# First loads of a stage requested in the preceding one, last stores awaited in the next one, and scores first in the slots of the cross stage: a decoder layer of five stages on one core

## What was changed

- Objects made ahead of the stages (`SelfAhead`, `OutputAhead`, `CrossAhead`) lay out the first buffers of a stage from the start of the memory, and hold the semaphores of their loads; the stage itself takes that range as one tensor. The preceding stage's SyncE program requests these loads in its last slots, sequence or tile, once the buffers that lie there are dead.
- `LateStores` holds semaphores of the last stores; a stage no longer waits for them at its end, and the next stage's SyncE program does, before its further loads.
- Projections: the first transposes wait for one identity matrix and not for both. The key/value weights of self-attention are split in place.
- Cross stage: scores are issued first in a slot; the 24 passes of a half stand in a range of 13 slots and not 15 (one slot in eight is left out), the second half begins 16 slots after the first and not 17, what follows a half comes one slot earlier, and ScalarE takes the turned result one slot earlier. The output weights are requested in the odd slots from 17 on and not in the even ones from 0 on, the second v at slot 20, x at slots 50 and 60. One more piece of the feed-forward weights is requested at slot 512.

```diff
+class LateStores:
+    def __init__(self, sem):
+        self.rows_stored = [sem(f"a_stored{i}") for i in range(2)]
+        self.scale_stored = [sem(f"i_scale_stored{i}") for i in range(2)]
+        self.blocks_stored = sem("i_stored")
+        self.att_stored = Signal(sem, "s_att_stored", dma=True)
+        self.kv_stored = Signal(sem, "s_kv_stored", per=2, dma=True)
+        self.query_stored = Signal(sem, "c_out_stored", per=2, dma=True)
+    def wait_projections(self, sp, blocks):
+        for i in range(2):
+            sp.wait_ge(self.rows_stored[i], 16 * (3 * TILES // 2))
+            sp.wait_ge(self.scale_stored[i], 16 * len(range(i, blocks, 2)))
+        sp.wait_ge(self.blocks_stored, 16 * blocks)
...
+class SelfAhead:
...
+    def load_first(self, sp):
+        at = At(0, 0)
+        sp.dma_start(self.ident[:, :], self.consts["ident"]).then_inc(self.ident_in, 16)
+        for n in range(2):
+            sp.dma_start(self.qkv0[:, n, :], self.qkv[n][0:S, :]).then_inc(self.qk_loaded[at], 16)
+        sp.dma_start(self.craw[:, :, :], self.ctxT[0, :, :, :]).then_inc(self.ctx_loaded[at], 16)
+    def load_weights(self, sp):
+        self.split.load(sp)
+    def load_rest(self, sp):
+        sp.dma_start(self.bias_sb[:, :, :], self.bias).then_inc(self.fixed_in, 16)
+        sp.dma_start(self.qkv0[:, 2, :], self.qkv[2][0:S, :]).then_inc(self.v_loaded[At(0, 0)], 16)
...
+class OutputAhead:
...
+    def load_first(self, sp):
+        self.load_att(sp, At(0, 0))
+        self.split.load(sp, 0, KC)
+        self.load_x(sp, At(0, 0))
+        self.load_att(sp, At(0, 1))
...
+class CrossAhead:
...
+    def load_first(self, sp):
+        sp.dma_start(self.mask_in[:, 0:S2], self.mask).then_inc(self.fixed_in, 16)
+        self.load_k(sp, 0)
+        self.load_q(sp, 0)
+        sp.dma_start(self.ident[:, :], self.consts["ident"]).then_inc(self.fixed_in, 16)
+        sp.dma_start(self.ident16[:, :], self.consts["ident16"]).then_inc(self.fixed_in, 16)
+        self.load_k(sp, 1)
+        self.load_q(sp, 1)
+        self.load_v(sp, 0)
...
@@ projections_block @@
+                if g == SLOTS - 3:
+                    sp.wait_ge(multiplied, 2 * TILES)
+                    sp.wait_ge(stored[0], 16 * (NORMED // 2 + 1))
+                    following.load_first(sp)
+                if g == SLOTS - 2:
+                    following.load_weights(sp)
+                if g == SLOTS - 1:
+                    following.load_rest(sp)
             store(SLOTS - 1)
-            for i in range(2):
-                sp.wait_ge(stored[i], 16 * (SLOTS // 2))
...
-            integers.finish(act)
...
-            pe.wait_ge(fixed_in, 32)
+            pe.wait_ge(ident_in, 16)
             transpose(0)
             for g in range(SLOTS):
+                if g == 1:
+                    pe.wait_ge(ident16_in, 16)
...
@@ self_attention_block @@
-            load_ctx(At(0, 0))
-            sp.dma_start(ident[:, :], consts["ident"]).then_inc(ident_in, 16)
-            load_qk(At(0, 0))
-            split.load(sp)
-            sp.dma_start(bias_sb[:, :, :], bias).then_inc(fixed_in, 16)
-            load_v(At(0, 0))
+            late.wait_projections(sp, blocks)
             load_qk(At(0, 1))
...
+                if last:
+                    sp.wait_ge(mixed_done[part_of(at - 1, GROUPS, GROUPS - 1)], mixed_done.count(part_of(at - 1, GROUPS, GROUPS - 1)))
+                    sp.wait_ge(kv_done[part_of(at - 1, KV_ITEMS, KV_ITEMS - 1)], kv_done.count(part_of(at - 1, KV_ITEMS, KV_ITEMS - 1)))
+                    sp.wait_ge(att_stored[at - 2], att_stored.count(at - 2))
+                    following.load_first(sp)
...
-            for at in (end - 1, end):
-                sp.wait_ge(att_stored[at], att_stored.count(at))
-                sp.wait_ge(kv_stored[at], kv_stored.count(at))
...
@@ output_block @@
-            load_att(At(0, 0))
-            split.load(sp, 0, KC)
-            load_x(At(0, 0))
-            load_att(At(0, 1))
             load_x(At(0, 1))
             split.load(sp, KC)
+            late.wait_self(sp)
...
+                if last:
+                    sp.wait_ge(out_stored[at - 3], out_stored.count(at - 3))
+                    following.load_first(sp)
...
-                sp.wait_ge(out_stored[At(TILES // 2 - 1, i)], out_stored.count(At(TILES // 2 - 1, i)))
...
@@ fused_cross_block @@
-    HALF_AT = 17
+    HALF_AT = 16
...
-    pass_slots = [[o for o in range(HALF_AT * half, HALF_AT * half + 15) if (begin[0] + o - MIX_AT) % QUARTER] for half in range(2)]
+    pass_slots = [[o for o in range(HALF_AT * half, HALF_AT * half + 13) if (begin[0] + o - MIX_AT) % QUARTER] for half in range(2)]
...
-            load_k(0)
-            load_q(0)
...
-            load_v(0)
-            load_v(1)
-            load_x(0)
-            load_x(1)
+            late.wait_queries(sp)
             for s in SLOTS:
-                if s % 2 == 0 and s // 2 < 2 * KC:
-                    split.load(sp, s // 2, s // 2 + 1)
...
+                if s % 2 == 1 and s // 2 - 8 in range(2 * KC):
+                    split.load(sp, s // 2 - 8, s // 2 - 7)
+                if s == 20:
+                    ahead.load_v(sp, 1)
+                if s in (50, 60):
+                    load_x((s - 50) // 10)
...
+                if s == HEADS:
+                    sp.wait_ge(scored, HEADS)
+                    ffn.load_late(sp, 1, 2)
                 if s == HEADS + 19:
                     sp.wait_ge(mixed_done, HEADS // QUARTER)
-                    ffn.load_late(sp)
+                    ffn.load_late(sp, 2, CHUNKS)
...
-                    t = tile_at(s, 52 + half)
+                    t = tile_at(s, 51 + half)
                     if t is not None:
                         take_turned(t, half)
...
-                    t = tile_at(s, 15 + HALF_AT * half)
+                    t = tile_at(s, 14 + HALF_AT * half)
                     if t is not None:
                         add(t, half)
...
             for s in SLOTS:
+                if s + LEAD < HEADS:
+                    scores(s + LEAD)
                 for half in range(2):
                     for step in range(PASSES):
                         t = tile_at(s, pass_slots[half][step * len(pass_slots[half]) // PASSES])
                         if t is not None:
                             project(t, half, step)
-                if s + LEAD < HEADS:
-                    scores(s + LEAD)
```

More of the change, by code:

```diff
@@ L193, in job @@
     def job(self, dram, high, raw, rest, pieces=1):
+        width = dram.shape[1] // pieces
         for k in range(KC):
             for piece in range(pieces):
-                cols = slice(piece * D // pieces, (piece + 1) * D // pieces)
+                cols = slice(piece * width, (piece + 1) * width)
                 self.loaded.append(self.sem(f"{self.name}_loaded{len(self.chunks)}"))
@@ L261, in root, with wait_self, wait_queries, __init__ @@
         act.activation(mv[:, 2:3], mv[:, 1:2], ACT.Sqrt, bias=eps[:, 0:1]).then_inc(self.std_done[at], 1)
+class LateStores:
[11 more added lines that the diff above has]
+        sp.wait_ge(self.blocks_stored, 16 * blocks)
+    def wait_self(self, sp):
+        for i in range(2):
+            at = At(B // 2 - 1, i)
+            sp.wait_ge(self.att_stored[at], self.att_stored.count(at))
+            sp.wait_ge(self.kv_stored[at], self.kv_stored.count(at))
+    def wait_queries(self, sp):
+        for i in range(2):
+            at = At(TILES // 2 - 1, i)
+            sp.wait_ge(self.query_stored[at], self.query_stored.count(at))
 class Integers:
-    def __init__(self, mem, psum, sem, kinds, items, round_up, ident):
+    def __init__(self, mem, psum, sem, late, kinds, items, round_up, ident):
         self.kinds, self.items, self.round_up, self.ident = kinds, items, round_up, ident
@@ L379, in store, with __init__ @@
             act.dma_start(kind["dst"](row), self.result[:, 0:kind["wide"] * kind["blocks"], :].rearrange("p k n -> p (k n)")).then_inc(self.stored, 16)
[L381 to L384 removed]
 def flat(t):
     return t[:, :, :].rearrange("p a n -> p (a n)")
[L391 removed]
+class SelfAhead:
+    def __init__(self, nc, sem, qkv, bias, ctxT, wkvT, consts):
+        self.qkv, self.bias, self.ctxT, self.consts = qkv, bias, ctxT, consts
+        with ExitStack() as given_up:
+            mem, _ = memory(nc, given_up)
+            self.ident = mem("s_ident", [P, P], F32)
+            self.bias_sb = mem("s_bias", [S, H, S], F32)
+            self.kv_raw, self.kv_rest = raw_and_rest(nc, given_up, "kv_w", [P, KC, 2 * KV])
+            self.qkv0 = mem("s_qkv0", [S, 3, D], F32)
+            self.craw = mem("s_ctx", [P, KC, S2P], F32)
+            self.cp = [mem(f"s_ctx_parts{i}", [P, 2, KC, S2P], F32R) for i in range(2)]
+            self.kv_high = mem("kv_w_high", [P, KC, 2 * KV], F32R)
+        self.size = 4 * (P + H * S + 2 * KC * 2 * KV + 3 * D + 5 * KC * S2P)
+        self.split = WeightSplitInPlace(sem, "kv_w")
```

(113 more changed lines are left out.)

208 lines of the change are left out of this document (75 added, 133 removed).

## The program it belongs to

```python
x = x + _L0_attn_ref(_layernorm(x), w_qkv, q_ln_w, q_ln_b, k_ln_w, k_ln_b, w_out)
#   qkv = clip(x @ w_qkv.T, -8, 8); q, k normalized; scores + ALiBi bias, causal softmax, @ v, @ w_out.T
x = x + _L0_xattn_ref(_layernorm(x), ctx_4096, ctx_4096, w_q, w_k, w_v, w_out, mask)
#   32 query heads over 8 key/value groups, masked softmax over 375 context rows, @ w_out.T
x = x + _L0_ffn_ref(_layernorm(x), w_gate, w_up, w_down)
#   qlinear(h, w) = fake_quant(h, -1) @ fake_quant(w, 1).T;  qlinear(silu(gate) * up, w_down)
```

## The kernel as it stood

| | |
|---|---|
| time, median of 3 runs | 2536.7 us (2526.53 to 2545.21) |
| the profiled execution: its time, its span | 2519.38 us, 2517.6 us |
| mean granted TensorE clock | 0.970 |
| busy: TensorE, its weight loads | 2313.5 us (92%), 1763.2 us (70%) |
| busy: VectorE, ScalarE, GpSimd | 1483.7 us (59%), 1181.5 us (47%), 903.4 us (36%) |
| moved by DMA | 350.69 MB, mean 139 GB/s |

### Its profile

One profiled execution on the slowest core, in us unless ns is written; L12 is line 12 of the kernel. 1 busy time (PEld: TensorE's weight loads), 2 busy tenths in 40 slices (PEclk: granted clock), 3 DMA queues, 4 the chain that ended last, 5 costly groups with the idle time before them and its releaser, 6 DMA issues. The chain is left out here.

```text
span 2517.6 us, 43017 instructions
## 1 busy us (share of the span) xinstructions
PE 2313.5 (92%) x15596; PEld 1763.2 (70%) x15596; DVE 1483.7 (59%) x3724; ACT 1181.5 (47%) x3107; POOL 903.4 (36%) x918
## 2 busy tenths in 40 slices
PE   5999999887999999969999779999899968999998
PEld 4888778766888888858888557777687744444444
DVE  5876775435566565553233168878887735555554
ACT  3443434434555565641111178888888832222221
POOL 2666662112333433300110156555655502222221
PEclk9999999998999999989999979999999989999999
DMA  4768978866444444263443383444534264111110
GB/s 179 241 202 216 222 217 217 224 165 211 146 149 153 155 155 146 85 244 101 108 125 93 87 189 95 110 122 113 163 94 128 79 232 161 42 42 43 42 43 34
DMA packets 149809, 350.69 MB, mean 139 GB/s; under 512 B 35344, under 2 KB 83216, under 8 KB 146416
## 3 DMA queue, kind: packets, MB, share of 16 engines
q1 hardware_dynamic: 134032, 315.41, 41.9%
q0 software_dynamic: 3968, 14.68, 2.7%
q10 hardware_dynamic: 11600, 17.86, 2.7%
HBM read 235.04 MB, written 112.86 MB: 138 GB/s over the span
## 5 line engine op out<-in xcount | busy, mean ns | idle before, releaser
L1575 ACT ACTIVATE x_prob<-x_prob,x_least 112x375 f32<-112x375 f32 x512 | 309.5, 606 | 81.6 <-DVE x_least L1656 78.9
L1656 DVE CUSTOM_DVE_ANT_0 x_prob<-x_score,x_hide 112x375 f32<-112x375 f32 x512 | 275.6, 544 | 93.4 <-issue 92.9
L138 PE MATMUL a_acc<-a_w_high,a_x_high 128*128 128x512 f32 x672 | 270.7, 403 | 14.5 <-POOL a_x_rest L561 8.1
L1782 PEld LDWEIGHTS x_turned_p<-x_ident,x_prob 112*125 112x125 f32 x1536 | 243.4, 193 | 53.3 <-POOL x_prob L1638 16.1
L1782 PE MATMUL x_turned_p<-x_ident,x_prob 112*125 112x112 f32 x1536 | 254.4, 275 | 24.2 <-ACT x_xqT L1604 11.5
L140 PE MATMUL a_acc<-a_w_high,a_x_rest 128*128 128x512 f32 x672 | 265.9, 396 | 0.0
L801 ACT ACTIVATE s_prob<-s_biased,s_least 112x112 f32<-112x112 f32 x512 | 193.1, 379 | 155.0 <-DVE s_least L908 152.7
L139 PE MATMUL a_acc<-a_w_rest,a_x_high 128*128 128x512 f32 x672 | 265.3, 395 | 0.0
L866 POOL TENSOR_TENSOR s_scaled<-s_prob,s_inverse 112x448 f32<-112x448 f32 x128 | 136.4, 1066 | 311.8 <-PE s_turned_p L991 253.4
L2059 POOL TENSOR_TENSOR f_h<-f_gated,f_upped 128x512 f32<-128x512 f32 x84 | 98.9, 1177 | 366.9 <-ACT f_gated L2041 365.5
L1638 POOL TENSOR_SCALAR x_prob<-x_prob,x_inverse 112x375 f32<-112x375 f32 x384 | 221.5, 594 | 0.0
(11 more groups left out here) (174 smaller groups left out, 5884.4 us busy)
## 6 DMA issues: line engine op xcount, KB each, us to landing
s_ctx<-in_ctxT SPq DMA_DIRECT2D x16, 1504.0 KB, 6.6
i_raw<-in_w_inner SPq DMA_DIRECT2D x22, 1024.0 KB, 10.9
x_q<-cross_q SPq DMA_DIRECT2D x96, 224.0 KB, 5.1
x_k<-cross_kT SPq DMA_DIRECT2D x96, 188.0 KB, 3.4
a_xin<-x_T SPq DMA_DIRECT2D x28, 512.0 KB, 7.6
cross_kT<-s_k2T SPq DMA_DIRECT2D x16, 752.0 KB
ffn_gate_up<-i_result ACTq DMA_DIRECT2D x22, 512.0 KB, 7.0
i_raw<-in_w_down SPq DMA_DIRECT2D x8, 1408.0 KB, 16.5
```

What stands on the lines that cost most here:

```text
L138: pe.matmul(out, a[0], b[0], start=first, stop=False)
L1575: act.activation(tile, tile, ACT.Exp, bias=least[u % RING][:, j:j + 1], scale=-1.0, accum_out=total[u % RING][:, j:j + 1]).then_inc(exp_do ...
L1656: dve.tensor_tensor_reduce(out=prob[u % RING][:, j, :], in0=score[h % SCORES][0:S, 0:S2], in1=hide[:, :], scale=-SCALE, scalar=-NEG, op0=A ...
L1782: ins = pe.transpose(turned_p[bank][0:SC, c, 0:S], prob[u % RING][:, j, c * SC:(c + 1) * SC], ident[0:S, 0:S])
```

## On the chip

The edit saved 2.9% of the run time.

The changed kernel took 2466.56 us (median of 4 runs, 2460.64 to 2470.58) against 2540.95 us for the kernel before on the same chip (median of 4, 2526.53 to 2546.54): a ratio of 0.9714, with a 95% interval of 0.9666 to 0.9761. That is 73 us less by the ratio; the forecast was 52 us less. The level moves between occasions by some 20 us for both kernels, so what follows compares ratios, and stretches of traces.

What follows compares the result with a forecast made beforehand. TensorE was taken to set the pace inside stages, with the change acting on its idle time; terms summed to 57 us, less 5 for delayed traffic, so 2536.7 - 52 gave about 2485 us, range 2457 to 2511.

Steps and rivals of the forecast that it cites:

- the start: Kernel start: first transposes no longer wait for the second identity matrix; 8 of TensorE's 21.2 us wait should go.
- the self entry: Entry of self-attention: loads are there at once, barrier and last eviction stay; 10 of 15.1 us should go.
- the output entry: Entry of the output stage: first weights and attention tile still rounded and subtracted after the barrier; 9 of 15.5 us go.
- the cross entry: Entry of the cross stage: last tile's turned queries still evicted and barrier passed; 12 of 21.1 us should go.
- the ramp behind the cross entry: First 30 us of the cross stage: DMA engines full, 11 us lost; later output weights should save 6 us.
- In the cross stage scores first and the eviction one slot earlier should take half of the 11.5 us: Steady cross stage: TensorE's 11.5 us of waiting for x_xqT should fall by half, counted as 6 us.
- the mechanism for a slower kernel: Cross stage passes in 11 slots, not 13, delay probabilities 2 us per half, plus crowding: about 2566 us; slower 0.03.
- 30 us of crowding by early loads: Preceding stages: early loads crowd their traffic, costing 30 us of the 86 us in the slower case.
- The 5 us taken off for crowding: Stage ends: 5 us deducted from the gain because early loads delay the preceding stage's last loads and stores.
- The last two terms: Following stage's early chunk was to save 2 us; shorter idle bringing the clock back sooner, 4 us.

## Looking back

### Why the prediction was right in its outcome, and which of its terms were wrong

The kernel got faster by 2.9% (2540.95 to 2466.56 us; 0.9714 of before, and 0.9686 when measured again). The forecast was 2485 us, with a range of 2457 to 2511 us. So 52 us were expected and 73 to 79 us came.

**The main cause.** Two things of similar size made the gain, and neither removed work: TensorE was busy 2313.5 us before and 2313.3 us after. The work at the entries of the stages (loads requested in the preceding stage, last stores awaited later, one identity matrix less to wait for at the start) is worth about 46 us: with the slots of the cross stage put back as they were, the changed kernel still took 0.9817 of the time of before. The new slots of the cross stage are worth about 33 us: put alone into the kernel before, they took it from 2521.45 to 2485.34 us, and in their steady part TensorE went from 92.4 to 99.5 busy us in 100.

**Right: which waits were open at the entries; each size was off by 2 to 4 us.** The forecast counted 8 us at the start; TensorE's wait there fell from 21.2 to 8.8 us, 12.4 us. What was left of the wait ended with the normalized tile, and not with the weights, whose split it waited for later and as long as before (6.4 us in both). At the self entry it counted 10 us and the wait fell from 15.1 to 3.1 us, 12.0 us. With both undone in the changed kernel, the kernel was 17.7 us slower (2461.86 against 2444.17 us). That this is near the 18 us of the forecast is partly luck: in the traces the two waits were 19.7 us longer, and self-attention, with its first loads late, took 8.4 us more behind them.

At the output entry it counted 9 us, and the wait fell by 6.9 us (15.5 to 8.6). It wanted what remains to be the rounding and subtraction of the first weights. In the trace it is a load again: the stage's identity matrix is still requested after the barrier, and TensorE waited for it before its first product:

```profile
1054.99 1.35 SPq L1259 DMA_DIRECT2D c_ident<-in_ident  x1
1057.39 6.89 DVE L214 TENSOR_TENSOR c_wo_rest<-c_wo_raw,c_wo_high 128x1024 fp32r<-128x1024 f32 x6
1061.08 0.80 PE L138 MATMUL c_acc<-c_wo_high,c_att_high 128*128 128x512 f32 x1 [8.63 <-DMA c_ident<-in_ident]
```

VectorE does a piece in 1.15 us (6.89 us for 6), so the first weights were ready near 1058.6 us; an estimated 2.5 us more lay there. And not all of the gain is the loads'. VectorE's idle time between its last instruction of self-attention and its first of the output stage fell from 6.14 to 1.93 us. The same interval at the cross border stayed (9.28 and 9.23 us), although there too the last stores are no longer awaited. The later waits for stores were not run alone, so how the 46 us divide between them and the loads is open.

At the cross entry it counted 12 us; TensorE's wait fell by 9.4 us (21.1 to 11.7), and the stretch before the first score from 362.3 to 353.8 us, 8.5 us. What the forecast left standing did stay: the last tile's queries are evicted, turned and split after the last product, and the clearing of semaphores and the barrier come behind. In the trace of before the first cross loads were requested at 1443.3 us and the first score came at 1452.9 us; in the changed kernel run again VectorE entered the stage at 1414.81 us and the first score followed at 1414.93 us. So the 9.6 us of load time are gone, while what lies between the split of the last queries and the first instruction of VectorE in the stage is the same in both (VectorE idle for 9.28 us before, 9.23 us after).

**Right: the ramp behind the cross entry, a little small.** It counted 6 us from taking the output weights out of the first slots. With the new slots in place, the loads ahead and the later weight requests took the stretch from the first to the last score from 531.0 to 521.4 us, 9.6 us; with the old slots, from 564.3 to 556.2 us, 8.1 us. In the first 10 us of the stage the DMA share was 1.06 before and 0.01 after, and the granted clock of the third 10 us was 0.67 before and 0.83 after. The clock took both: it was 0.66 there with only the slots changed, and 0.66 with everything but the slots changed.

**Wrong: "In the cross stage scores first and the eviction one slot earlier should take half of the 11.5 us".** This term was put at 6 us and measured 33. The forecast looked at one wait of TensorE in the steady stage and took the rest of the idle 7.6 us in 100 as given. In most of the tiles' periods of 36.8 us stood three waits: 0.85 us for a copy of VectorE, 0.97 us for an eviction of ScalarE and 0.71 us for an addition of VectorE, 2.5 us together; over the tiles they sum to 8.5, 11.5 and 9.4 us, 29.4 us. With only the slots changed they sum to 2.6 us, so they are 26.8 of the 33 us.

The third shows how a slot plan makes waits. In the plan of before, the last pass of a projected half stood in slot 14 and the addition in slot 15. VectorE works on scores that TensorE made two slots earlier, so it came to slot 15 while the last pass was still to run, stood idle for it 16 times (18.1 us), and what it was to do next came late: the scores' masking, the copy that the turned tile's bank waited for, and the addition that the second half waited for. With the passes in two slots less and the addition two slots behind the last of them, VectorE stood idle for it 3 times. This edit alone took 21 us off the time (0.9917 of before), removed the wait for the copy and took the one for the addition from 9.4 to 1.7 us. The page "Perfetto Trace Analysis" of the Trainium skill, in its section "Tensor Engine Instruction (MATMUL, LD_WEIGHTS)", says that the queues of VectorE, ScalarE and GpSimd are strictly first in, first out. The traces agree: one stalled addition delayed a copy that doesn't depend on it, and the wait for that copy (8.5 us) went away with the stall.

**Wrong: the mechanism for a slower kernel.** The forecast had the passes, crowded into 11 slots instead of 13, delay the probabilities by 2 us in each half. By the kernel's own slot numbers it is 12 instead of 13, and the packing alone made the kernel faster by 21 us. A slot has no fixed length in this program, so passes that are moved from one slot to another cost only what they make an engine wait, and the packed plan made no new wait in the rows of TensorE in the cross stage (the largest growth was 1.0 us, for the probabilities that ScalarE copies, 8.6 to 9.6 us). The other part, 30 us of crowding by early loads, didn't show either, as told below.

**Scores first alone is worth little.** Alone it took 0.9987 of the time of before (interval 0.9967 to 1.0008). The stretch of the scores fell by 6.4 us in its trace. Together with the packing, which takes away the same two waits, it may add little. The third wait is that for the turned tile's eviction: 11.8 us with scores first alone, 12.2 us with the packing alone, 0.9 us with all three edits. That the earlier eviction is its cause is read from these numbers and the slot numbers, as that edit was not run alone.

**The 5 us taken off for crowding.** The changed kernel's first profile seemed to bear this out and more: its first stage was 26 us longer than before from its first transpose to self-attention (582 against 556 us), with 47.7 us of waits for rounded tiles and blocks inside. Run again, the same stage took 547 us with 21.7 us of such waits, and without the early loads of self-attention they were 24.2 us. So no crowding by the early loads is shown, and a few us of it aren't excluded: the waits and stretches that got shorter at the entries and in the cross stage sum to more than 80 us in the traces, and the times show 73 to 79 us. What made the first profile's stage long stays open. The kernel before was 17 to 20 us slower on that occasion too. The DMA engines were busy 0.83 of the stage in the long execution and 0.82 in the short one, but moved 211 and 223 GB/s.

**The last two terms, and the sum.** The forecast counted 2 us for the feed-forward stage; its entry gained 4.5 us (53.4 to 48.9 us from the last cross score). It counted 4 us for a clock that comes back sooner. At the self entry the granted clock of the first 10 us was 0.50 before and 0.77 after, behind 15.1 and 3.1 us of waiting, but in the first 10 us of the cross stage it was 0.50 in both. Its part is inside the stretches above and wasn't isolated. Without the slots the forecast comes to 46 us, and 46 us were measured; that is a sum of terms which were too small (start, self entry, ramp, feed-forward stage) and too large (output and cross entry), so the agreement of the sum is partly luck. The one large miss, 27 us on the slots, nearly reaches from the forecast to the lower end of the range, 28 us below it; and run again, on an occasion on which the kernel before took 2523.52 us and not the 2536.7 us that the forecast starts from, the changed kernel took 2444.17 us, below that end.

### What to carry to other kernels

When the engine that sets the pace is busy 92% in a steady stage, list all its repeated short waits with their counts before pricing a slot plan: three waits of mostly under 1 us, in most of the 14 tiles, were 29 us of 564. An addition that stood one slot behind the last product it needed, on an engine that could run ahead by two slots, stalled that engine and with it what was queued behind. Loads across a stage border are worth the wait that ends with them, less the eviction and barrier that stay: here 7 to 12 us at each of three borders, each predicted to within 3 us from the waits' rows. Move every load that the first instruction waits for: one identity matrix left behind the barrier ended the wait at the output entry.

### What the runs showed of the hardware

The median recorded length of a cross score's matmul was 338 ns before and with the packing alone, and 406 ns in every kernel with scores first, although the stage became faster and the instruction was the same:

```profile
L1764 PE MATMUL x_score<-x_k,x_q x512: 331/338/657, 1452.9 to 2017.2; 96*112 96x376 f32 x171
L1810 PE MATMUL x_score<-x_k,x_q x512: 393/406/657, 1450.0 to 1971.4; 96*112 96x376 f32 x171
```

The page "Perfetto Trace Analysis" of the Trainium skill says in its section "Tensor Engine Instruction (MATMUL, LD_WEIGHTS)" that the end of a TensorE instruction is estimated by the profiler and not observed. That fits these rows: what stands ahead of the matmul changed. That its cost didn't is not shown by them alone, but the stage as a whole took 6.4 us less with scores first alone, where 68 ns more for each of 512 matmuls would have been 35 us more.

The first stage, where the DMA engines are 0.8 busy, took 547 and 582 us from first transpose to self-attention in two executions of the same code on two occasions, while each of the other stages repeated within 1 us.
